# Softmax attention in two 64-row halves of TensorE's array, and linear attention in a new order

## The edit

Softmax attention. Each projection and output unit is now worked in two contraction halves of 64 rows, and units are put in pairs: while one uses rows 0 to 63 the other uses rows 64 to 127, and after 8 steps they change sides. A pair has 16 steps, spread over 7 or 8 score tiles. Value matmuls are split likewise, in 16 of 64 rows where there were 8 of 128, in two parts before and after the filler. Score tiles rotate through two PSUM pairs where there were three; the third holds the value sums, one bank for each query block. The transposes of x and of the attention output leave TensorE and are made by the DMA queues. The loop goes tile by tile, and the output units are placed anew. Weight gathers of the feed-forward stage are moved.

Linear attention. The transpose of q is made by a DMA. The contexts contract over all 128 rows with v in two tiles whose other half is zero. Key sums stand first in a step, the k projection stands between the two attends, and v comes after both; the output projection waits for each bank half by itself.

The core of the diff:

```diff
     def plan(it):
+        n0, even, dense = it * NTL, (2,) * 8, (2, 2, 2, 2, 3, 3, 2)
+        three = "k0v0 q0k1 v1q1 k2v2 q2k3 v3q3"
         if it == 0:
+            put_pair(0, ("v", 0, 3), ("q", 0, 1), 4, 4, 4, 4)
+            put_pair(5, ("q", 0, 2), ("q", 0, 3), *even)
+            put(range(15, 56, 8), three, dense)
         elif it < 8:
+            put((1, 11, 21, 30, 41, 51), three, even)
+        elif it in (9, 10):
+            put(range(4, 53, 8) if it == 9 else (4, 15, 26, 34, 42, 50, 58), "k0v0 q0o0 k1v1 q1o0 k2v2 q2k3 v3q3", dense)
+        elif it < 15:
+            put(range(4, 61, 8), "k0v0 q0o0 k1v1 q1o0 k2v2 q2o0 k3v3 q3o0", dense)
         else:
+            for i in range(4):
+                put_pair(n0 + 4 + 8 * i, out(), out(), *dense)
+            for i in range(3):
+                put_pair(n0 + (42, 50, 57)[i], ("o", 1, 2 * i), ("o", 1, 2 * i + 1), *dense)
...
+    def pe_pair(t, first, second, lo, hi):
+
+        if lo == 0:
+            pe_free(t, first)
+            pe_ready(t, first)
+            pe_ready(t, second)
+        sides = ((first, 6, 0), (second, 7, 1))
+        if first[0] == "v":
+            sides = sides[::-1]
+        if lo == 8:
+            t.wait_ge(sm["fmh"], V("fmh", first))
+        for step in range(lo, hi):
+            for unit, b, side in sides:
+                ins = pe_step(t, unit, b, rows64[side ^ step // 8], step % 8, step == 0, step == 15)
+                if step == 15:
+                    ins.then_inc(sm["fmm"], N("fmm", unit))
+            if step == 7:
+                ins.then_inc(sm["fmh"], N("fmh", first))
...
     def pe_scores(t, i):
-        if i >= 3:
-            t.wait_ge(sm["ex"], V("ex", i - 3))
+        if i >= 2:
+            t.wait_ge(sm["ex"], V("ex", i - 2))
...
+        side = (i + part) % 2
         for kl in range(2):
-            for qb in range(2):
-                for hh in range(2):
+            for hh in range(2):
+                for qb in (side, 1 - side):
+                    r = rows64[qb ^ side]
                     a = hh * 512 + kl * 256 + qb * 128
-                    ins = t.matmul(o_ps[:, qb * 2 + hh, 0:65], e_sb[i % NE][:, a:a + 128],
-                                   v_h[it % 2][:, 2 * m + kl, hh, 0:65],
+                    ins = t.matmul(o_ps[:, qb, hh, 0:65], e_sb[i % NE][r, a:a + 128],
+                                   v_h[it % 2][r, 2 * m + kl, hh, 0:65],
...
-        for w in range(nt // 2 + 1):
-            if 2 * w + 3 < nt:
-                pe_scores(t, 2 * w + 2)
-                pe_scores(t, 2 * w + 3)
-            if w > 0:
-                pe_values(t, 2 * w - 2)
-                pe_values(t, 2 * w - 1)
-            if w < nt // 2:
-                unit, lo, hi = fillers(w)
-                if unit:
-                    pe_unit(t, unit, lo, hi)
+        for i in range(nt):
+            m = i % 8
+            if m > 1:
+                pe_values(t, i, 0)
+            if i + 2 < nt:
+                pe_scores(t, i + 2)
+            if m == 1:
+                pe_values(t, i - 1, 1)
+                pe_values(t, i, 0)
+            first_, second, lo, hi = fillers(i)
+            if second:
+                pe_pair(t, first_, second, lo, hi)
+            elif first_:
+                pe_unit(t, first_)
+            pe_values(t, i, 1 if m else 0)
...
             for c in range(NCH):
-                ins = t.matmul(C[c // 4][:, c % 4, :], kp[r, j % 2, c * 128:(c + 1) * 128],
-                               vb[r, j % 2, c * 128:(c + 1) * 128], start=(u == 0 and c % 4 == 0), stop=True,
-                               skip_group_check=True, tile_position=(b * 64, 0))
+                ins = t.matmul(C[c // 4][:, c % 4, :], kp[:, j % 2, c * 128:(c + 1) * 128],
+                               vb[:, b, c * 128:(c + 1) * 128], start=(u == 0 and c % 4 == 0), stop=True,
+                               skip_group_check=True)
...
+            if p >= 0:
+                keysums(p)
             if j < nj:
                 proj(j, x_q, "wq", 0, "bq_")
-            if p >= 0:
-                pe_flip(t, qn_[:, p % 2, :], 5, "qt", (n, p))
-            if j < nj:
-                proj(j, x_k, "wk", 6, "bk_")
             if p >= 0:
                 attend(p, 0)
                 context(p, 0)
             if j < nj:
-                proj(j, x_v, "wv", 0, "bv_")
+                proj(j, x_k, "wk", 6, "bk_")
             if p >= 0:
                 attend(p, 1)
                 context(p, 1)
+            if j < nj:
+                proj(j, x_v, "wv", 0, "bv_")
             if p >= 0:
+                output(p)
...
+                for hf in range(2):
+                    a.wait_ge(sm["bv_"], V("bv_", (n, j, hf)))
+                    for b, r in enumerate((slice(0, 64), slice(64, 128))):
+                        ins = a.copy(vb[r, b, hf * 512:(hf + 1) * 512], half[hf][r, :])
```

More of the change, by code:

```diff
@@ L314, in emit @@
     half = [wide[i][:, k, :] for i in range(3) for k in range(2)] + [b[:] for b in bank]
-    o_ps = half[6][:, 0:264].rearrange("p (b e) -> p b e", b=4)
+    o_ps = wide[2][:, :, 0:132].rearrange("p b (h e) -> p b h e", h=2)
+    rows64 = [slice(64 * i, 64 * i + 64) for i in range(2)]
     def flip(i):
@@ L399, in emit @@
[L399 to L420, removed]
+    PLAN, routed, placed = {}, [0], [0]
@@ new lines, in emit, with fillers @@
+    for it in range(NIT):
+        plan(it)
+    assert routed == [4] and placed == [32]
+    TAIL = [[("o", 1, u) for u in us] for us in
+            ((6, 7), (8, 9), (10, 11), (12,), (13, 14), (15, 16), (17,), (18, 19), (20, 21), (22,),
+             (23, 24), (25, 26), (27,), (28, 29), (30,), (31,))]
+    TAILED = [u for us in TAIL for u in us]
+    FIRST = [("k", 0, 0), ("v", 0, 0), ("q", 0, 0), ("k", 0, 1), ("v", 0, 1), ("k", 0, 2), ("v", 0, 2), ("k", 0, 3)]
+    def fillers(n):
+        return PLAN.get(n, (None, None, 0, 0))
@@ L421, in emit, with ended @@
+    def ended(w):
+        return [unit for n in (2 * w, 2 * w + 1) for unit in fillers(n)[:2] if unit and fillers(n)[3] == 16]
+    UNITS = FIRST + [unit for w in range(NIT * 32) for unit in ended(w)] + TAILED
     ROPED = [u for u in UNITS if u[0] in "kq" and u[1] < NIT]
@@ L423, in emit @@
     DVE_ROPED = [("k", 0, 2), ("k", 0, 3)]
+    PAIR_SIDE = {unit: i for entry in PLAN.values() for i, unit in enumerate(entry[:2])}
     def roped(e, unit):
@@ L475, in emit @@
-    GATHER_W1 = [14 * 32 + w for w in (11, 15, 20, 24, 27, 31, 35, 38)]
-    GATHER_W2 = [15 * 32 + w for w in (8, 9, 11, 12, 14, 15, 17, 18, 20, 21, 23, 24, 26, 27, 29, 30)]
+    X_STATS = {5 * 32 + 4 * tt: tt for tt in range(8)}
+    X_STATS.update({6 * 32 + 16 + 2 * (tt - 8): tt for tt in range(8, NT)})
+    X_APPLY = {6 * 32 + 10 + 2 * tt: tt for tt in range(NT)}
+    X_TURN = {6 * 32 + 11 + 2 * tt: tt for tt in range(NT)}
+    F_STATS = {14 * 32 + 8: 2, 14 * 32 + 24: 3, 15 * 32 + 6: 0, 15 * 32 + 7: 1}
@@ L580, in pool_attn_a @@
                 pool_rstd(g, key)
[L581 to L585, removed]
+            for unit in ended(w):
+                if unit == ("r", 1):
+                    pool_router(g, 1, 0)
+                elif unit in ROPED:
+                    pool_rope(g, unit)
             if w in GATHER_W1:
@@ L592, in pool_attn_a @@
                 gather_w1(g, 1, 0, range(c, c + 1))
[L593 to L598, removed]
+        g.wait_ge(sm["rope"], V("rope", ("q", 15, NG - 1)))
+        for c in range(NFC):
+            g.wait_ge(sm["fmm"], V("fmm", ("o", 1, 6 + c)))
+            gather_w2(g, 1, 0, range(c, c + 1))
     def gather_w1(g, n, s, cs):
@@ L720, in pool_attn_b @@
                 g.wait_ge(sm["rdv"], V("rdv", (3, 0, "idx")))
[L721 to L724, removed]
+            if 0 <= i < 8:
+                gather_w1(g, 3, 0, range(i, i + 1))
+                gather_w2(g, 3, 0, range(i, i + 1))
             elif i == 8:
@@ L819, in sp_attn_a @@
                 load_router(sy, 1, 0)
-            if (it, w % 32) in ((14, 24), (15, 14)):
-                for i in range(2) if it == 14 else range(2, 4):
-                    stored(sy, (0, 0, o_tile(0, 24 + 2 * i)))
-                    load_o(sy, 1, i)
+            if it == 15 and w % 32 in (6, 10, 14, 19):
+                i = (6, 10, 14, 19).index(w % 32)
+                stored(sy, (0, 0, o_tile(0, 24 + 2 * i)))
+                load_o(sy, 1, i)
+            if w % 32 == 1 and 0 < it < 15:
+                sp_turn_o(sy, it - 1, 1)
+            if (it, w % 32) == (15, 16):
+                sp_turn_o(sy, 14, 1)
+            if w % 32 == 17:
+                sp_turn_o(sy, it, 0)
+            if w in X_TURN:
+                sp_turn_x(sy, X_TURN[w])
             if (it, w % 32) in ((13, 4), (13, 12)):
@@ L834, in sp_attn_a @@
                     load_x(sy, 1, (1, k), f"ld{k + 4}", F_[1].xt[:, k, :], 0, k)
-            unit = ended(w)
-            if unit is None:
-                continue
-            if unit in ROPED:
-                swap_rows(sy, unit)
```

(188 more changed lines are left out.)

319 lines of the change are left out of this document (130 added, 189 removed).

## The computation

```python
x = x + attn_a(layernorm(x))   # softmax attention with rotary embedding
x = x + ffn(layernorm(x))      # expert chosen per sequence, gelu, 1024 -> 2048 -> 1024
x = x + attn_b(layernorm(x))   # causal linear attention in buckets of 64
x = x + ffn(layernorm(x))      # the same feed-forward block

# attn_a
scores = softmax(einsum('bhqd,bhkd->bhqk', q, k) / sqrt(D))
out = einsum('bhqk,bhkd->bhqd', scores, v) @ Wo.T

# attn_b
q = softmax(q * scale)
k = elu(k * scale) + 1
context = cumsum(einsum('bhund,bhune->bhude', bk, bv))   # per bucket of 64 rows
context = context / (k_cumsum + EPS), shifted by one bucket
attn = einsum('bhund,bhude->bhune', bq, context) @ Wo.T
```

## Where the time went without the edit

| | |
|---|---|
| time, median of 3 runs | 2841.8 us (2835.68 to 2994.87) |
| profiled execution | 2834.83 us, span of its slowest core 2833.3 us |
| spans of the 8 cores | 2817.8 to 2833.3 us |
| granted TensorE clock | 0.994 to 0.997 |
| TensorE busy | 2745.1 us (97%) |
| TensorE weight loads | 1479.6 us (52%) |
| ScalarE busy | 1594.1 us (56%) |
| VectorE busy | 978.1 us (35%) |
| GpSimd busy | 1021.8 us (36%) |
| chain that ended last | PE 93%, ACT 2%, issue 2%, DVE 1% |

### One profiled run, no edit

The page is one execution under the profiler, slowest core; times in us unless marked ns, Lnnn a source line. Parts: engine busy times, 40 slices in busy tenths (PEclk is TensorE's granted clock), DMA queues, the critical chain, the costliest instruction groups (busy, mean ns, idle before and its releaser), DMA issues.

```text
span 2833.3 us, 67642 instructions; the slowest of 8 cores (2817.8 to 2833.3 us)
## 1 busy us (share of the span) xinstructions
PE 2745.1 (97%) x25186; PEld 1479.6 (52%) x25186; DVE 978.1 (35%) x1824; ACT 1594.1 (56%) x1864; POOL 1021.8 (36%) x1121
## 2 busy tenths in 40 slices
PE   4999999999999999999999998999999999999999
PEld 3666666666666665444444444445445444444444
DVE  6222225522222223232222214666666622222221
ACT  5999999988988897132332323444444432222222
POOL 5544445544434453032252212333334432232221
PEclk9999999999999999999999999999999999999999
DMA  5141123122122238554566216233325472554220
GB/s 155 34 71 30 45 62 88 45 82 65 43 73 73 73 78 199 170 125 101 124 126 130 75 57 149 75 98 108 90 75 119 87 171 75 127 117 114 75 77 36
DMA packets 203386, 263.25 MB, mean 93 GB/s; under 512 B 119040, under 2 KB 139584, under 8 KB 203072
## 3 DMA queue, kind: packets, MB, share of 16 engines
q1 hardware_dynamic: 174544, 197.78, 23.9%
q0 software_dynamic: 28528, 61.14, 13.8%
HBM read 211.92 MB, written 67.11 MB: 98 GB/s over the span
## 4 chain that ended last, share of the span: by engine, by line
PE 93%; ACT 2%; issue 2%; DVE 1%; DMA 0%; POOL 0%; SPq 0%; ACTq 0%; another core or an unknown queue 0%; DVEq 0%; POOLq 0%
PE wide L1177 16%; PE wide L1155 16%; PE bank L1072 11%; PE wide L1052 10%; PE wide L1196 8%; PE bank L1018 7%; PE wide L1211 7%; PE bank L1307 4%; PE bank L1022 4%; PE bank L1029 4%; PE bank L1211 4%; ACT af L1807 1%; ACT e_sb L1725 1%; PE bank L1025 1%; PE wide L1242 1%
## 5 line engine op out<-in xcount | busy, mean ns | idle before, releaser
L1725 ACT ACTIVATE e_sb<-wide 128x1024 bf16<-128x1024 f32 x1024 | 972.0, 1036 | 101.9 <-PE wide L1052 79.7
L1155 PE MATMUL wide<-f_xnT,w1s 128*128 128x512 bf16 x2048 | 447.6, 379 | 0.0
L1177 PE MATMUL wide<-h_sb,w2s 128*128 128x512 bf16 x2048 | 445.8, 379 | 0.0
L1733 ACT ACTIVATE h_sb<-wide,b1f 128x512 bf16<-128x512 f32 x256 | 175.7, 687 | 469.2 <-PE wide L1155 468.2
L1072 PE MATMUL bank<-v_h,e_sb 128*128 128x65 bf16 x8192 | 348.4, 194 | 8.3 <-issue 5.0
L1072 PEld LDWEIGHTS bank<-v_h,e_sb 128*128 128x128 bf16 x8192 | 286.2, 98 | 118.6 <-issue 118.0
L1052 PE MATMUL wide<-q_h,k_h 64*128 64x256 bf16 x4096 | 320.4, 273 | 9.4 <-ACT e_sb L1725 7.2
L1155 PEld LDWEIGHTS wide<-f_xnT,w1s 128*128 128x128 bf16 x2048 | 200.1, 98 | 240.6 <-issue 0.5
L1177 PEld LDWEIGHTS wide<-h_sb,w2s 128*128 128x128 bf16 x2048 | 200.4, 98 | 239.9
L1575 DVE SCALAR_TENSOR_TENSOR f_xt<-wide,f_xt 128x512 f32<-128x512 f32 x128 | 88.6, 692 | 561.8 <-PE wide L1196 484.7
L553 POOL TENSOR_TENSOR rt<-rsw,sin_t 128x512 bf16<-128x512 bf16 x126 | 145.3, 1153 | 344.5 <-DMA rsw<-raw 344.5
(11 more groups left out here) (249 smaller groups left out, 3090.9 us busy)
## 6 DMA issues: line engine op xcount, KB each, us to landing
f_xt<-xs SPq DMA_DIRECT2D x64, 512.0 KB, 4.3
x_res<-xin SPq DMA_DIRECT2D x44, 512.0 KB
rsw<-raw SPq DMA_DIRECT2D x512, 32.0 KB, 1.9
xs<-x_res SPq DMA_DIRECT2D x32, 512.0 KB, 3.4
xs<-f_xt SPq DMA_DIRECT2D x32, 512.0 KB, 4.8
b_xt<-xs SPq DMA_DIRECT2D x32, 512.0 KB
xs<-b_xt SPq DMA_DIRECT2D x32, 512.0 KB, 2.9
yout<-f_xt SPq DMA_DIRECT2D x32, 512.0 KB, 5.1
```

The lines of the kernel that those rows point to most:

```text
L1155: ins = t.matmul(half[fc % 2], f.w1[s][:, c, fc * 128:(fc + 1) * 128], f.xnT[G % 2][:, c, :], start=(c == 0), stop=(c == NCH - 1))
L1177: ins = t.matmul(half[2 + jc % 2], f.w2[s][fc // 8][:, fc % 8, jc * 128:(jc + 1) * 128], f.h[:, fc, :], start=(fc == 0), stop=(fc == NFC - 1))
L1725: a.activation(e_sb[i % NE][:], wide[i % 3][:].rearrange("p a b -> p (a b)"), AF.Exp, scale=INV_SCALE_A).then_inc(sm["ex"], N("ex", i))
L1733: a.activation(F_[n].h[:, fc, :], half[fc % 2], AF.Gelu, bias=b1f[:, s, fc:fc + 1]).then_inc(sm["hev"], N("hev", (n, G, fc)))
```

## Timing with the edit

Change in run time: +5.8%.

The changed kernel takes 3004.69 us (median of 4 runs) against 2839.91 us before: a ratio of 1.058 with an interval of 1.054 to 1.062.

What follows compares the result with a forecast made beforehand. TensorE was taken to hold the softmax cadence, with at most about 100 us to be had there. Softmax 45 less tail 14 plus linear attention 38 gave 69 us, from 2842 to about 2772 us, range 2710 to 2865.

Steps and rivals of the forecast that it cites:

- TensorE's changes between 64 and 128 rows: Softmax attention: switching between 64-row and 128-row work costs some 0.2 us in two tiles; all-64-row halves remove it.
- TensorE holds the pace of the whole stage: Softmax attention: TensorE, at 2.01 us per window of two score tiles, holds the cadence of the exponentials, 1.048 us apart.
- half value matmuls: Softmax attention: 16 value matmuls per tile in place of 8, taken at 22 to 25 ns each.
- values 0.36 to 0.40 us a tile, scores 0.21: Softmax attention: with pairs at 0.37, these give 0.95 to 0.99 us a tile; the stage gains about 45 us.
- 1.00 with unevenness between tiles: Softmax attention: the forecast time per tile in us, raised from 0.95 to 0.99 for unevenness.
- The tail of output projections: Before the feed-forward stage: eight more output units fall there at 1.7 us each, 14 us back.
- Linear attention was to give 38 us: Linear attention: without q's transpose on TensorE and with ScalarE's copies holding it less, 1.2 us off each of 32 steps.
- The strongest way to the other side: Softmax attention: half matmuls not overlapping at 65 columns keep 32 ns; stage grows some 55 us, kernel about 2870 us.

## Afterwards

### Why the prediction was wrong

The main cause is that TensorE ran out of instructions. In 64-row halves a score tile needs 16 value matmuls instead of 8, and TensorE's program in the softmax stage grew from 135 to 224 blocks of 16 KB. TensorE stood still again and again until 1.25 to 1.65 us after the next block had landed: 86.7 us in 107 gaps on the slowest core, 5.9 us in 25 before. Half clock was granted for 78.5 us of the stage, 23.9 before, and fell again with the gaps in both runs that took them away. With half the value instructions at the same columns, in the same halves and order (the second head's probabilities were left out), the gaps fell to 16.0 us, the stage from 1222.1 to 1111.9 us and the kernel from 3003 to about 2893. That is 110 of the stage's 149 us, of which 71 are the gaps themselves, up to 24 the clock, and some 21 tiles that got shorter without a late block. The other 39 stay with the new structure.

Point by point:

- That TensorE's changes between 64 and 128 rows cost about 0.1 us in a full tile, and that all-64-row work would remove them, was right. A full tile went from 1.005 to 0.90 us, and with the values alone put back to 128 rows it took 1.12. That TensorE holds the pace of the whole stage was not: before, iterations 1 to 5 already ran at 0.944 to 0.978 us a tile, ScalarE's own 0.949, and only from iteration 6 on mostly at 1.03 to 1.11. So there was little to win in a third of the stage.
- The half value matmuls were priced at 22 to 25 ns each, 0.36 to 0.40 us a tile, from the smallest matmuls of the trace. They took 16 ns, 0.25 a tile: mis-sized, in the direction that made the forecast careful.
- The step that failed is the one from the rate of a full tile to the stage: "values 0.36 to 0.40 us a tile, scores 0.21" and the pairs were added up as if the array's time were all, for a gain of 45 us; the stage lost 149. The page before showed 25186 matmuls, each with a weight load, and the queue that brings their instructions. Nothing in the sum asked what 8192 more value matmuls, each with its load, would do to it. The runs showed 89 more blocks in the stage, 81 us more spent waiting behind their landings, and 55 us more at half clock.
- "1.00 with unevenness between tiles" also stood for too little. Even groups of 8 tiles without a gap behind a landing and at full clock took 8.24 and 8.81 us, 1.03 and 1.10 a tile, against 7.79 and 8.50 before. TensorE waits at each group's end for the sums to be normalised, 24.9 us in all against 2.8. Putting the scores first in every tile gained 0.06 and 0.12 us a group and no more.
- The tail of output projections was put at 14 us. The stretch that holds it, from the first w1 matmul to the first output projection of linear attention, grew by 15.7: right as far as this shows.
- Linear attention was to give 38 us and gave none (530.8 to 533.6). The mechanism was right: an undisturbed step went from 16.82 to 15.37 us, 1.45 less where 1.2 was forecast. But four steps took 23 to 25 us, because the load of a tile for the last stage now stood behind the transpose of q on SyncE, and VectorE's statistics of it stood ahead of work that TensorE waited for. With that load moved forward the stage took 496.9 us, 34 less than before the change. That is not the 46 us that 1.45 in each of 32 steps would give: the last ten steps or so take about 16.7 us in the changed kernel, and TensorE waits some 1.1 us in each for VectorE's scaled q. Why VectorE is late there stays open.
- The strongest way to the other side was named as half matmuls that do not overlap, at about 2870 us. They overlap. The slowdown had another cause and went past the range (2710 to 2865), to 3005.

What a block that lands late costs also hangs on what else the DMA queues carry. In the changed kernel 30 of 43 blocks that landed with the DMA engines over 60% taken left TensorE waiting for over 0.8 us, and 7 of 84 that had them nearly alone. Traffic alone does not do it: such blocks are a fifth of all both before (27 of 135, of which 3 left it waiting) and after, and with the added transposes kept but about 160 blocks in the stage, 8 of 40 and 1 of 24 did, in the runs with half the value matmuls and with 128-row ones. In the changed kernel 20.6 us of the waits lay behind landings ahead of which the small packets of the transposes held over a fifth of the engines, and 32.8 where GpSimd's weight loads did. No run took the transposes away at 224 blocks, so how much they add there stays open.

### What to carry to other kernels

A split that leaves the array's columns alike but doubles the instructions has a second price: count the instructions of the engine that sets the pace, compare the blocks on its instruction queue per microsecond, and look in the chain for "issue" in the middle of a run of matmuls, where the program has no wait. When a new wait goes into the in-order queue of the engine that issues the DMAs, list every load behind it and ask which in-order engine stands on that load. And a run whose total does not move may hold two effects that cancel, as the one with 128-row values did (82 us of gaps gone, 91 us of row changes back): read the parts before the total.

### What the runs showed of the hardware that was not expected

- Value matmuls of 64 rows and 65 columns in alternate halves, each with its weight load, started 16 ns apart on average (16 in 0.25 us). Full ones had started 32 ns apart, so the halves overlap even at that size.
- Two changes between 64-row and 128-row work per tile cost 0.22 us (1.12 against 0.90).
- At one block of 257 matmuls and weight loads per 5.5 us, TensorE ran dry for over 0.8 us behind 30 of the 43 blocks that landed with the DMA engines over 60% taken; in the two runs with about 160 blocks in the stage it lost 4 and 16 us. When it ran dry it started again 1.25 to 1.65 us after the landing.
- The blocks came late in the supply: in the 42 stops of over 1 us, TensorE had started between 0 and 116 matmuls and weight loads since the transfer of the block that it then waited for began, and in the stop of 4.45 us none, as that transfer began 0.40 us into the stop and took 2.63 us.
- A wait on a semaphore long reached was not free on TensorE: 32 in a row added 2.3 us, about 71 ns each, partly at half clock (4007 us against 2838, in 512 windows).
